# Attention loop with 64-row score tiles, the product as stationary operand, fused norms and earlier routing

**Trace summary.** The page is one execution under the profiler, slowest core; times in us unless marked ns, Lnnn a source line. Parts: engine busy times, 40 slices in busy tenths (PEclk is TensorE's granted clock), DMA queues, the critical chain, the costliest instruction groups (busy, mean ns, idle before and its releaser), DMA issues. The chain is left out here.

```text
span 398.3 us, 6241 instructions
## 1 busy us (share of the span) xinstructions
PE 320.8 (81%) x2097; PEld 258.3 (65%) x2097; DVE 242.1 (61%) x648; ACT 200.0 (50%) x381; POOL 217.5 (55%) x273
## 2 busy tenths in 40 slices
PE   0798498898889873420699999999999999999960
PEld 0664264465556552320489899998999989898960
DVE  7731437789999997850157656566575566655410
ACT  1453367866666530000366566665666656665600
POOL 5260601444566675577065284775847578484780
PEclk9887579999999995555589999999999999999995
DMA  6930390000021112531743454345454543100020
GB/s 200 357 101 0 130 320 0 28 26 28 1 81 54 56 54 80 172 132 43 255 134 117 150 160 150 127 127 194 134 164 132 182 134 100 48 20 8 26 81 13
DMA packets 34248, 43.00 MB, mean 108 GB/s; under 512 B 4354, under 2 KB 27600, under 8 KB 34088
## 3 DMA queue, kind: packets, MB, share of 16 engines
q1 hardware_dynamic: 28648, 32.84, 26.3%
q0 software_dynamic: 4608, 9.53, 7.1%
q10 hardware_dynamic: 960, 0.23, 0.3%
HBM read 30.71 MB, written 14.81 MB: 114 GB/s over the span
## 5 line engine op out<-in xcount | busy, mean ns | idle before, releaser
L820 DVE TENSOR_TENSOR w_lo<-w_raw,w_hi 128x512 fp32r<-128x512 f32 x56 | 44.9, 802 | 62.4 <-ACT w_hi L571 62.4
L565 ACT ACTIVATE g_f<-ps_s,b_cols 128x512 f32<-128x512 f32 x64 | 44.1, 688 | 62.5 <-PE ps_s L1051 62.3
L460 POOL DMA_INDIRECT out_dram<-res,token x32 | 34.0, 1062 | 50.3 <-DVE res L811 42.8
L1051 PE MATMUL ps_s<-x_hi,w_hi 128*128 128x512 f32 x128 | 52.2, 408 | 0.7 <-DVE x_lo L784 0.7
L1051 PE MATMUL ps_s<-x_hi,w_lo 128*128 128x512 f32 x128 | 51.5, 402 | 0.0
L1051 PE MATMUL ps_s<-x_lo,w_hi 128*128 128x512 f32 x128 | 51.3, 401 | 0.0
L827 DVE TENSOR_TENSOR g_lo<-g_f,g_hi 128x512 fp32r<-128x512 f32 x64 | 47.9, 749 | 3.9 <-ACT g_hi L575 3.9
L452 POOL DMA_INDIRECT acc<-out_dram,token x32 | 37.2, 1161 | 16.3 <-issue 10.4
L431 POOL DMA_INDIRECT slots<-row,slot_i x32 | 31.9, 998 | 21.3 <-DVE row L771 13.4
L575 ACT ACTIVATE g_hi<-g_f 128x512 fp32r<-128x512 f32 x64 | 39.8, 622 | 0.3
L571 ACT ACTIVATE w_hi<-w_raw 128x512 fp32r<-128x512 f32 x56 | 34.8, 622 | 0.0
(11 more groups left out here) (214 smaller groups left out, 780.1 us busy)
## 6 DMA issues: line engine op xcount, KB each, us to landing
w_raw<-in_L_ffn_W_dram SPq DMA_DIRECT2D x64, 256.0 KB, 2.9
slots<-pad_row SPq DMA_DIRECT2D x1, 4160.0 KB, 14.8
xg<-slots SPq DMA_DIRECT2D x7, 520.0 KB, 4.0
x_all<-in_x_dram SPq DMA_DIRECT2D x4, 512.0 KB, 9.4
c_all<-in_ctx_dram SPq DMA_DIRECT2D x4, 512.0 KB, 9.6
out_dram<-x_all SPq DMA_DIRECT2D x8, 256.0 KB, 2.1
b_b<-in_L_ffn_b_dram SPq DMA_DIRECT2D x1, 1024.0 KB, 7.1
xg<-slots SPq DMA_DIRECT2D x4, 130.0 KB, 2.4
```

The source lines that it names most:

```text
L460: nc.gpsimd.indirect_dma_start(out_rows, bass.IndirectOffsetOnAxis(ap=token[:, e % 3, t:t + 1], axis=0), res[:, t, :], None, bounds_check= ...
L565: nc.scalar.activation(g_f[:, g % 3, :], ps_s[:, (g % 2) * CAP:(g % 2 + 1) * CAP], ACT.Gelu, bias=b1_cols[:, g:g + 1]).then_inc(gelu_done, 1)
L820: nc.vector.tensor_tensor(w_lo[(e + 1) % 2][:, j, :], w_raw[:, j, :], w_hi[(e + 1) % 2][:, j, :].bitcast(F32), ALU.subtract).then_inc(w_lo ...
L1051: last = mm(bank, a, b[:, s, k, :], start=(n == 0), stop=(n == 3 * KC - 1))
```

**Old kernel.**

| what | value |
|---|---|
| median of 3 runs | 400.37 us (400.06 to 401.05) |
| profiled execution, its own time | 400.03 us |
| its span in the profile | 398.3 us |
| busy: TensorE / weight loads / VectorE / ScalarE / GpSimd | 320.8 / 258.3 / 242.1 / 200.0 / 217.5 us |
| mean granted TensorE clock | 0.89 |

**Computes.**

```python
# per sequence: q = layernorm(x), k = v = ctx; log_f = log_sigmoid(fg), cs = cumsum(log_f)
D = exp(where(tril, cs[t] - cs[s] + ig[s], -inf) - max_log_D)
C = (q_h @ k_h.T / sqrt(32)) * D
h = (C / (max(|C.sum(-1)|, exp(-max_log_D)) + 1e-6)) @ v_h
x = x + layernorm(concat_heads(h)) * ln_scale
# experts, on r = layernorm(x)
top2 of (r @ Wr + br); gates = softmax(top2); rank of each pair within its expert; keep rank < 512
x = x + sum over the kept pairs of gate * (gelu(r @ W1[e] + b1[e]) @ W2[e] + b2[e])
```

**Patch.** The scores take 64-row halves: `q_diag` has two column blocks instead of four, and each 64-row half of the key tile is multiplied on its own. In the attend product `cmat` is the stationary operand and the values move, so that the result comes out with tokens on rows; the copy and the turning back are dropped. Each norm is an affine pass on VectorE (first) or ScalarE (`row`), with GpSimd giving the reciprocal root alone. Scores are scaled when the queries are laid out. `scatter`, `slots_of`, `routing`, `heads_joined` and `x1_of` are functions of a batch. Stages stand at these lags, before and after: x1 3 and 3, statistics of x1 4 and 3, row 5 and 3, transposes 7 and 4, router 7 and 5, ranking and slots 9 and 6, scatters 9 (10 from step 17) and 6 (half of batch 5's at step 17). The first expert's splits and a table load move ahead. The diff, cut:

```diff
-        STEPS = UNITS + 8
+        STEPS = UNITS + 5
...
+                if (b := batch_at(step, 3)) is not None:
+                    pool.wait_ge(x1_stats, b + 1)
+                    if b >= 1:
+                        pool.wait_ge(row_ready, b)
+                    link(nc.gpsimd.tensor_scalar(rs_1[:, :], mv_1[:, :, 1], LN_EPS, None, ALU.add))
+                    link(nc.gpsimd.tensor_tensor(rs_1[:, :], rs_1[:, :], eps_half[:, 0:2], ALU.pow))
+                    for i in range(2):
+                        last = nc.gpsimd.tensor_scalar(nb_1[:, i:i + 1], mv_1[:, i, 0:1], rs_1[:, i:i + 1], -1.0, ALU.mult, ALU.mult)
+                    last.then_inc(x1_rstd, 1)
+                if step == UNITS + 1:
+                    scatter(5, [1])
+                if (b := batch_at(step, 6)) is not None:
+                    scatter(b, [0])
                 if (b := batch_at(step, 2)) is not None:
...
-                if (b := batch_at(step, 3)) is not None:
-                    hh = h_sb[:, b % 2, :, :]
-                    pool.wait_ge(h_normed, b + 1)
-                    link(nc.gpsimd.tensor_tensor(hh, hh, lns[:, :].unsqueeze(1).broadcast_to([P, 2, D]), ALU.mult))
-                    x1 = x_all[:, 2 * b:2 * b + 2, :]
-                    nc.gpsimd.tensor_tensor(x1, hh, x1, ALU.add).then_inc(x1_ready, 1)
...
-                b = batch_at(step, 9) if step < UNITS + 1 else batch_at(step, 10)
...
+                if (b := batch_at(step, 6)) is not None and b != 5:
+                    scatter(b, [1])
...
+                for a in range(2):
+                    last = nc.scalar.activation(q_diag[:, u % 2, :, a, :], xcT[:, u, 0:KC, :], ACT.Identity,
+                                                scale=q_side[:, a:a + 1])
...
+            first_high(range(3))
...
+            first_high(range(3, 5))
...
+            first_high(range(5, PIECES))
...
+                if (b := batch_at(step, 6)) is not None and b <= 5:
+                    pair_exp(b)
+                if (b := batch_at(step, 5)) is not None:
...
-                if 0 <= step - 1 < UNITS:
-                    act.wait_ge(oT_done, step)
-                    if step >= 2:
-                        act.wait_ge(o_done, step - 1)
-                    nc.scalar.activation(oT_sb[:, :], ps_o[:, :], ACT.Copy).then_inc(oT_copied, 1)
...
+                if (b := batch_at(step, 1)) is not None:
+                    act.wait_ge(o_done, 2 * b + 1)
+                    if b >= 1:
+                        act.wait_ge(h_stats, b)
+                    nc.scalar.activation(o_sb[:, 0, :], ps_o[:, 0:NH * DV], ACT.Copy).then_inc(o_taken[0], 1)
...
+                if (b := batch_at(step, 3)) is not None:
+                    act.wait_ge(x1_rstd, b + 1)
+                    if b >= ROWS:
+                        act.wait_ge(rows_out[(b - ROWS) % 2], 64 * ((b - ROWS) // 2 + 1))
+                    for i in range(2):
+                        last = nc.scalar.activation(row[:, b % ROWS, i, 0:D], x_all[:, 2 * b + i, :], ACT.Identity,
+                                                    bias=nb_1[:, i:i + 1], scale=rs_1[:, i:i + 1])
+                    last.then_inc(row_ready, 1)
+                if (b := batch_at(step, 5)) is not None and b >= 6:
+                    pair_exp(b)
+            nc.scalar.preload_act_table_set("gelu_and_others")
...
+            first_low(range(2))
...
+            first_low(range(2, 5))
...
+                dve.wait_ge(f_taken, b + 1)
+                dve.wait_ge(o_done, 2 * b + 2)
+                nc.vector.tensor_tensor(o_sb[:, 1, :], ps_r[:, 0:NH * DV], f_sb[:, :], ALU.add).then_inc(o_taken[1], 1)
+                dve.wait_ge(o_taken[0], b + 1)
+                dve.wait_ge(o_taken[1], b + 1)
+                osb = o_sb[:, :, :].rearrange("p i (h n) -> p (i h) n", h=NH)
+                dn = den[:, :, :].rearrange("p i h -> p (i h)")
+                link(nc.vector.scalar_tensor_tensor(out=dn, in0=osb[:, :, DH], scalar=-1.0, in1=osb[:, :, DH],
+                                                    op0=ALU.mult, op1=ALU.max))
+                link(nc.vector.scalar_tensor_tensor(out=den[:, :, :], in0=den[:, :, :], scalar=NORM_EPS,
+                                                    in1=floor_n[:, :, b * NH:(b + 1) * NH], op0=ALU.add, op1=ALU.max))
+                link(nc.vector.reciprocal(den[:, :, :], den[:, :, :]))
+                link(nc.vector.tensor_tensor(hh.rearrange("p i (h d) -> p (i h) d", h=NH), osb[:, :, 0:DH],
+                                             dn.unsqueeze(2).broadcast_to([P, 2 * NH, DH]), ALU.mult))
+                for i in range(2):
+                    last = nc.vector.bn_stats(stat[:, i, :], hh[:, i, :])
+                link(last)
+                for i in range(2):
+                    last = nc.vector.bn_aggr(mv_h[:, i, :], stat[:, i, :])
+                last.then_inc(h_stats, 1)
+                dve.wait_ge(h_stats, b + 1)
+                for i in range(2):
+                    last = nc.vector.scalar_tensor_tensor(out=hh[:, i, :], in0=hh[:, i, :], scalar=mv_h[:, i, 0:1],
+                                                          in1=lns[:, :], op0=ALU.subtract, op1=ALU.mult)
+                link(last)
+
+            def x1_of(b):
+
+                dve.wait_ge(h_rstd, b + 1)
+                for i in range(2):
+                    x1 = x_all[:, 2 * b + i, :]
+                    last = nc.vector.scalar_tensor_tensor(out=x1, in0=h_sb[:, b % 2, i, :], scalar=rs_h[:, i:i + 1], in1=x1,
+                                                          op0=ALU.mult, op1=ALU.add)
+                last.then_inc(x1_ready, 1)
+                dve.wait_ge(x1_ready, b + 1)
+                for i in range(2):
+                    last = nc.vector.bn_stats(stat_1[:, i, :], x_all[:, 2 * b + i, :])
+                link(last)
+                if b >= 1:
+                    dve.wait_ge(x1_rstd, b)
+                for i in range(2):
+                    last = nc.vector.bn_aggr(mv_1[:, i, :], stat_1[:, i, :])
+                last.then_inc(x1_stats, 1)
...
+                if (b := batch_at(step, 6)) is not None:
+                    slots_of(b)
...
+                    heads_joined(b)
...
+                    x1_of(b)
...
+                    routing(b)
+                if step < 3:
+                    first_low([5 + step])
...
             def scores(u):
-                pe.wait_ge(q_ready, HPC * (u + 1))
+                pe.wait_ge(q_ready, u + 1)
                 if u >= 1:
                     pe.wait_ge(c_ready, u)
                 for k in range(KC):
-                    last = mm(ps_s[:, k * 512:(k + 1) * 512], xcT[:, u, KC + k, :],
-                              q_diag[:, u % 2, k, :, :].rearrange("p j s -> p (j s)"), start=True, stop=True)
+                    for g in range(2):
+                        half = slice(64 * g, 64 * (g + 1))
+                        at = g * 512 + k * 2 * P
+                        last = mm(ps_s[:, at:at + 2 * P], xcT[half, u, KC + k, :],
+                                  q_diag[half, u % 2, k, :, :].rearrange("p j s -> p (j s)"), start=True, stop=True,
+                                  skip_group_check=True)
                 last.then_inc(s_done, 1)
...
             def attend(u):
                 pe.wait_ge(c_ready, u + 1)
                 pe.wait_ge(v_ready, u + 1)
-                if u >= 1:
-                    pe.wait_ge(oT_copied, u)
+                if u >= 2:
+                    pe.wait_ge(o_taken[u % 2], u // 2)
+                if u >= 6 and u % 2 == 0:
+                    pe.wait_ge(hot_ranked, (u - 4) // 2)
+                bank = (ps_o, ps_r)[u % 2]
                 for h in range(NH):
-                    at, col = OW * (h % 2), (h // 2) * P
-                    last = mm(ps_o[at:at + OW, col:col + P], v_aug[:, u, h * DV:h * DV + OW], cmat[:, u % 2, h * P:(h + 1) * P],
+                    last = mm(bank[:, h * DV:(h + 1) * DV], cmat[:, u % 2, place(h):place(h) + P], v_aug[:, u, h * DV:(h + 1) * DV],
                               start=True, stop=True, skip_group_check=True)
-                last.then_inc(oT_done, 1)
-
-            def turn_back(u):
-
-                pe.wait_ge(oT_copied, u + 1)
-                if u >= 1:
-                    pe.wait_ge(o_taken, u)
-                turned = (u + 1 - 7) // 2 + 1
-                if turned >= 1:
-                    pe.wait_ge(rowT_ready, turned)
-                for m in range(NH // 2):
-                    last = nc.tensor.transpose(ps_t[:, m * P:(m + 1) * P], oT_sb[:, m * P:(m + 1) * P], ident[:, :])
                 last.then_inc(o_done, 1)
 
...
+                if (b := batch_at(step, 6)) is not None:
                     pe.wait_ge(picked, b + 1)
...
+                if (b := batch_at(step, 4)) is not None:
+                    pe.wait_ge(row_ready, b + 1)
+                    if b >= 1:
+                        pe.wait_ge(rowT_ready, b)
...
```

(170 more changed lines are left out.)

137 lines of the change are left out of this document (14 added, 123 removed).

**Estimate beforehand.** The prediction took VectorE and TensorE as both near their limit in the loop. From 400.4 us it subtracted 8 for the loop, 15 for the tail and 1 for the table load: 376 us, range 367 to 386.

**Outcome.** Slower: a run takes 11.6% more time than it did.

| what | before | after |
|---|---|---|
| median | 400.71 us (4 runs) | 447.32 us (4 runs, 445.43 to 449.70) |
| ratio | | 1.116, 95% interval 1.111 to 1.120 |
| profiled execution, its own time | 400.03 us | 445.43 us |
| its span | 398.3 us | 443.7 us |
| granted TensorE clock, mean | 0.89 | 0.75 |

The account below looks back on a forecast made before the run.

Parts of the forecast that it names:

- The attention products: TensorE in the loop, per unit: scores from 1.98 to 1.0 to 1.4 us, attend product about 2.1, one more than before.
- Net gain of 0.6 to 1 us a unit, 8 us off the loop: TensorE gain per unit from scores, attend product and dropped turning back with its wait; 8 us taken off the sixteen units.
- 0.8 us a unit less: VectorE in the loop: loses the row normalisation and a copy, gains two fused passes, about 0.8 us a unit.
- A new wait on ScalarE: In the loop, ScalarE writes the row only after a GpSimd round trip, ahead of the next exponential; no separate size given.
- The tail: Last attend product to end of last scatter: 41.3 us becomes an estimated 26, sixteen scatters become twelve, saving 15 us.
- up to 1 us was forecast: Before the expert stage: the table load moved ahead of the experts gives up to 1 us.
- The way to the other side: Small attend products cost 0.25 us instead of 0.13, load not hidden: units grow 30 us, about 407 us; slower given 0.03.

**Why the prediction was wrong.**

The main cause of the measured 46.6 us: TensorE's granted clock, 1.00 in the loop before, was 0.52 in the loop after (nearly always the level of 1.2 GHz in place of 2.4 GHz), so the products of the loop took about 1.85 times as long. The loop from 60 us to the last attend product grew from 86.6 to 149.1 us. Two parts of the change together account for the loss. One is a moved VectorE instruction, for which TensorE then waits up to 3.0 us in every second step: put back, it gives 37.5 us. The other is the scores in 64-row products of 256 columns in place of 128 rows by 512: put back as well, they give some 10 us more, and the kernel is at 400.0 us. The forecast 376 us stays out of reach even then, with a clock of 0.83 in the loop, and what keeps it there is open.

- **The attention products.** The forecast was 1.0 to 1.4 us a unit for the scores as overlapping halves and 2.1 us for the attend product. At full clock they took 1.13 and 1.87 us, so the first was right and the second 0.2 us too high. At half clock, where nearly all of the loop ran, they took 2.08 and 3.46 us.
- **Net gain of 0.6 to 1 us a unit, 8 us off the loop.** This is the step that failed. It added durations from a trace at full clock and took the clock as given; the loop grew by 62.5 us instead. At full clock the gain was there, and larger: 0.07 us from the two products, 0.66 us for the turning back and about 0.65 us for the wait before it (8.4 us in 13 waits), some 1.4 us a unit. The forecast's own terms also add up to more than it took: 0.6 to 1.0 from the scores, 1.0 lost on the attend product and 1.36 gained with the turning back are 0.9 to 1.3 us.
- **VectorE.** The forecast was 0.8 us a unit less. Over the whole execution its busy time fell from 242.1 to 233.5 us, about 0.5 us a unit. It did not bound the changed loop: there it waited 70.6 us for scores.
- **A new wait on ScalarE.** The forecast looked for the harm in ScalarE's row behind GpSimd. That wait exists (46.2 us in seven waits from 60 to 209 us), but TensorE waited for something else: the VectorE read that frees the state's bank moved from the head of the step to behind `cmat` and the slots, and all of TensorE's waiting in the loop, 18.5 us in seven waits, is for it. The move stood in the diff. With that one instruction put back and nothing else, the kernel took 409.8 us in place of 447.3.
- **That it is the clock, not the waiting alone.** With the order left as it was and two useless products of 512 columns put ahead of that wait, the kernel took 409.7 us and the loop's clock rose from 0.52 to 0.83, although TensorE was still idle for 10.8 us of the loop. With the read put back it was idle for 2.5 us, and the clock was 0.64.
- **The products' part.** Either thin product alone, in the old order, left the clock near full: the 64-row scores 0.94 and 391.6 us, against 400.0 for the kernel before; the attend product with 33 moving columns for each load 0.93 and 402.9 us, where the clock fell from 1.00 to 0.50 with TensorE busy throughout. In the new order with the wait removed, the clock was 0.64, with TensorE busy 110.7 of 113.2 us. With full-row scores besides, it was 0.83 and the kernel took 400.0 us (ratio 0.988, 0.983 to 0.992). So the 64-row scores cost clock even where there is hardly a gap. How much of what is left, 0.83 in place of 1.00, is the attend product's and how much the rest of the new order's was not separated: no run puts the old attend product into the new order.
- **The tail.** Forecast: 26 us from the last attend product to the end of the last scatter, in place of 41.3, a saving of 15 us. Measured: 209.1 to 233.6 us, 24.5 us; with the start of the expert stage the tail went from 48.6 to 31.5 us. The size was right. Its count of scatters in the old tail was not: twenty lie there and not sixteen, and twelve now, as forecast. From the last scatter to the first expert product it is 7.0 us in place of 7.4, 0.4 us where up to 1 us was forecast, and the expert stage did not change (203.1 us in both), as forecast.
- **The way to the other side.** The rival in the forecast, 407 us, had each small attend product at 0.25 us because its load is not hidden. They did take 0.22 us, but by the clock: at full clock it was 0.12 us. That 0.22 lies near 0.25 is luck: the rival priced one product, while the clock nearly doubled all of them. The 3% given to slower rested on that rival alone; none of the ways considered was a lower clock.

The Trainium skill, on the page "TensorE: Matmul & The Clock Gate", section "Part 1: The HAM clock gate (the "warmup" mystery)", says that "the default state is throttled, and activity releases the throttle". The trace agrees in part: the granted clock reads 0.50 and 1.00, and added products raised it. But a stretch in which the profile shows TensorE busy for 10.00 of 10 us was granted 0.50, so busy time in the profile did not by itself release it here. The same page, section "HAM oscillation — how this bites in real kernels", has a loop that loses the clock again in every turn to a wait for DMA; here the wait is for VectorE, up to 3.0 us, and two products put ahead of it raised the clock of the loop from 0.52 to 0.83. With the wait removed the clock was still only 0.64, so the waits are a part of the cause and not the whole.

**What to carry to other kernels.**

Before pricing a change to a loop that TensorE nearly fills, ask whether the clock that those durations were taken at will hold. Here products with fewer rows or columns, and a wait of up to 3.0 us in every second turn, together lost it, and then the untouched products paid too. Follow each instruction that frees a buffer to its new place in program order: one read of 0.43 us, moved behind the step's main VectorE product, cost 37.5 us, more than the 17.1 us by which the tail got shorter. Where the clock drops, compare busy time with granted clock in stretches, and try useless wide products ahead of the wait: if the kernel gets faster with more work to do, the clock is part of the loss.

**What the runs showed of the hardware.**

- TensorE busy for 10.00 of 10 us at a granted clock of 0.50, with products of 33 columns per 128x128 load and of 64 rows by 256 columns.
- Useless work made the kernel 37.6 us faster: with fourteen fp32 products of 512 columns put ahead of the waits, the clock of the loop was 0.83 in place of 0.52.
- The clock fell without a gap: from 1.00 to 0.50 between 122 and 128 us of the kernel before with the attend product's operands exchanged, TensorE busy for 6.00 of 6 us.
- Products on alternating 64-row halves overlap: at full clock 1.13 us for the same 1,024 fp32 columns that took 1.98 us on full rows.
- With the moved read and the scores both put back, ten runs spread from 393.55 to 403.30 us, at mean clocks of 0.859 to 0.884; thirteen runs of the kernel before beside them spread from 397.89 to 403.30 us. Whether the clock makes the wider spread is not shown.
